# One stage for the chunk tables, the node products and their rows, between the second convolution and the flow

## The edit

The three stages become one, `flow_tables`, with one barrier at its end.

- The products go in 7 rounds, six of 16 blocks and one of 2. One transpose takes four blocks (128 columns of X), straight from X; four transposes fill one bank of PSUM, and one ACT copy takes all 512 columns out. Block j of each four lies on partitions 32j to 32j+31, and its product is made there, with a copy of the weights on these partitions, into bank j of four. ACT copies each bank out, four blocks at a time. PE transposes the next round ahead of the products of this one.
- The table work stays on DVE, now beside the products; POOL clears the sums.
- SP stores each round's rows in two DMAs once ACT has copied them (14 in all), and issues the table DMAs behind them, on the same queue. No engine waits in the stage for the stored rows or for the tables that are read back: POOL waits for the rows ahead of its first gather, SP and DVE for the tables ahead of the first turn that needs them.
- The weights `wpq` are loaded four times, to four groups of 32 partitions (8 loads instead of 2).

```diff
-        block_tables(nc, "blocks", below[1], first[1], jump, col, ones, tab_i, tab_f, off_s, blk_s, less_first_s, loops,
-                     wt, wh, bias_h, wn2_h, ident)
-        node_products(nc, "pq", [(X, C, C, None)], False, [wt["wpq"]], 2 * H, Z, 2 * H, ident)
-        pq_rows(nc, "pqrows", Z, qp_dram, YHF)
+        flow_tables(nc, "tables", below[1], first[1], jump, col, ones, tab_i, tab_f, off_s, blk_s, less_first_s, loops,
+                    wt, wh, bias_h, wn2_h, ident, X, Z, YHF, qp_dram, tables_in, qp_stored)
         flow(nc, go, "flow", s_src, s_dst, s_ea16, qp_dram, bwd_dram, Z, F, wt, ident, col, col2, ones, ones_b,
-             lower_b, upper_b, first[1], jump, ea16_copied, (off_s, blk_s, less_first_s, shared_rows, shared_hot), *by_target)
+             lower_b, upper_b, first[1], jump, ea16_copied, tables_in, qp_stored, (off_s, blk_s, less_first_s, shared_rows, shared_hot), *by_target)
...
-    sp.wait_ge(reread, (len(rows) + 1) * 16)
...
+    G = P // C
+    rounds = [(b, min(G * G, NB - b)) for b in range(0, NB, G * G)]
+
+    def groups(b, n):
+        return [(k, min(G, n - k * G)) for k in range(-(-n // G))]
...
+        pq_p = [own.enter_context(nc.psum_tensor(f"{tag}_pq_p{j}", [P, 512], FP32)) for j in range(G)]
+        turned = [sb1(f"turned{n}", [P, 512]) for n in range(2)]
...
+            to = qp_dram.rearrange("(b p) c -> p b c", p=P)
+            of = by_block(PQ, 2 * H)
+            for r, (b, n) in enumerate(rounds):
+                sp.wait_ge(saved, sum(min(G, m) for _, m in rounds[:r + 1]))
+                sp.dma_start(to[:, b:b + n, 0:H], of[:, b:b + n, H:2 * H]).then_inc(qp_stored, 16)
+                sp.dma_start(to[:, b:b + n, H:2 * H], of[:, b:b + n, 0:H]).then_inc(qp_stored, 16)
             sp.wait_ge(tables, 1)
-            put_tables(sp, tab_i, tab_f, (off_i, blk_i), less_first, (row_off, row_blk), to_row, stored, reread)
+            put_tables(sp, tab_i, tab_f, (off_i, blk_i), less_first, (row_off, row_blk), to_row, stored, tables_in)
...
+            nc.gpsimd.memset(F[:, :], 0.0).then_inc(sums_cleared, 1)
+            nc.gpsimd.memset(PQ[:, NB * 2 * H:NB1 * 2 * H], 0.0).then_inc(sums_cleared, 1)
+            pool.wait_ge(sums_cleared, 2)
...
+            def transpose(r):
+                b, n = rounds[r]
+                for k, m in groups(b, n):
+                    at = (b + k * G) * C
+                    last = nc.tensor.transpose(turned_p[0:m * C, k * P:(k + 1) * P], X[:, at:at + m * C], ident[:, :])
+                last.then_inc(transposed, 1)
+            transpose(0)
+            for r, (b, n) in enumerate(rounds):
+                pe.wait_ge(turned_out, r + 1)
+                if r + 1 < len(rounds):
+                    transpose(r + 1)
+                if r:
+                    pe.wait_ge(saved, sum(min(G, m) for _, m in rounds[:r]))
+                for k, m in groups(b, n):
+                    for j in range(m):
+                        last = nc.tensor.matmul(pq_p[j][:, k * P:(k + 1) * P], turned[r % 2][j * C:(j + 1) * C, k * P:(k + 1) * P],
+                                                wt["wpq"][j * C:(j + 1) * C, :], start=True, stop=True)
+                last.then_inc(multiplied, 1)
...
+            def save(r):
+                b, n = rounds[r]
+                act.wait_ge(multiplied, r + 1)
+                for j in range(min(G, n)):
+                    ks = sum(j < m for _, m in groups(b, n))
+                    if ks == 1:
+                        to, of = PQ[:, (b + j) * P:(b + j + 1) * P], pq_p[j][:, 0:P]
+                    else:
+                        to = PQ[:, b * P:(b + ks * G) * P].rearrange("p (k j w) -> p k j w", j=G, w=P)[:, :, j, :]
+                        of = pq_p[j][:, 0:ks * P].rearrange("p (k w) -> p k w", w=P)
+                    nc.scalar.activation(to, of, ACT.Copy).then_inc(saved, 1)
+            for r, (b, n) in enumerate(rounds):
+                act.wait_ge(transposed, r + 1)
+                wide = min(G, n) * C
+                nc.scalar.activation(turned[r % 2][0:wide, 0:len(groups(b, n)) * P], turned_p[0:wide, 0:len(groups(b, n)) * P],
+                                     ACT.Copy).then_inc(turned_out, 1)
+                if r:
+                    save(r - 1)
+            save(len(rounds) - 1)
...
 
-        (wt["wpq"][:, 0:H], w["L1_gnn_Wf1"][0:C, :]), (wt["wpq"][:, H:2 * H], w["L1_gnn_Wf1"][C:2 * C, :]),
+        *((wt["wpq"][g * C:(g + 1) * C, half * H:(half + 1) * H], w["L1_gnn_Wf1"][half * C:(half + 1) * C, :])
+          for g in range(P // C) for half in range(2)),
...
-def pq_rows(nc, tag, PQ, qp_dram, F):
-
-    PQv = by_block(PQ, 2 * H)
-    with ExitStack() as own:
-        sem = Semaphores(nc, own, tag)
-        stored = sem("stored")
-        cleared = sem("cleared")
-        block = own.enter_context(nc.Block())
-
-        @block.sync
-        def _(sp):
-            to = qp_dram.rearrange("(b p) c -> p b c", p=P)
-            sp.dma_start(to[:, :, 0:H], PQv[:, :, H:2 * H]).then_inc(stored, 16)
-            sp.dma_start(to[:, :, H:2 * H], PQv[:, :, 0:H]).then_inc(stored, 16)
-            sp.wait_ge(stored, 32)
-
-        @block.vector
-        def _(dve):
-            nc.vector.memset(F[:, :], 0.0).then_inc(cleared, 1)
-
-            nc.vector.memset(PQ[:, NB * 2 * H:NB1 * 2 * H], 0.0).then_inc(cleared, 1)
-            dve.wait_ge(cleared, 2)
...
-            shared_turns(sp, loops, load_both)
+            shared_turns(sp, loops, load_both, between=lambda: sp.wait_ge(tables_in, 3 * 16))
...
+            pool.wait_ge(qp_stored, QP_STORES * 16)
...
-            shared_turns(dve, loops, keys, finish)
+            shared_turns(dve, loops, keys, finish, lambda: dve.wait_ge(tables_in, 3 * 16))
...
```

More of the change, by code:

```diff
@@ L87 @@
 COPIES = 2
+QP_STORES = 2 * -(-NB // 16)
 def before(i, u, bufs=2):
@@ L191, in build @@
         pool_weights_in = sem("pool_weights_in")
+        tables_in, qp_stored = sem("tables_in"), sem("qp_stored")
         copies = (dst_copied, copied)
@@ L525, in _, with flow_tables @@
                 last.then_inc(summed, 1)
-def block_tables(nc, tag, below, begin, jump, col, ones, tab_i, tab_f, row_off, row_blk, to_row, loops, wt, wh, bias_h, wn2_h, ident):
+def flow_tables(nc, tag, below, begin, jump, col, ones, tab_i, tab_f, row_off, row_blk, to_row, loops, wt, wh, bias_h, wn2_h, ident,
+                X, PQ, F, qp_dram, tables_in, qp_stored):
     ch, CQ = CHS, table_chunks(CHS) // P
+    G = P // C
+    rounds = [(b, min(G * G, NB - b)) for b in range(0, NB, G * G)]
+    def groups(b, n):
+        return [(k, min(G, n - k * G)) for k in range(-(-n // G))]
     with ExitStack() as own:
@@ L543, in block_tables @@
         blk_i, off_i = sb1("blk_i", [P, 2, CQ], I32), sb1("off_i", [P, 2, CQ], I32)
-        total_p, late_p, turned_p, joined_p = (own.enter_context(nc.psum_tensor(f"{tag}_{n}", [P, 512], FP32))
-                                               for n in ("total_p", "late_p", "turned_p", "joined_p"))
+        total_p, late_p, joined_p, turned_p = (own.enter_context(nc.psum_tensor(f"{tag}_{n}", [P, 512], FP32))
+                                               for n in ("total_p", "late_p", "joined_p", "turned_p"))
+        pq_p = [own.enter_context(nc.psum_tensor(f"{tag}_pq_p{j}", [P, 512], FP32)) for j in range(G)]
+        turned = [sb1(f"turned{n}", [P, 512]) for n in range(2)]
         wf2_t = sb1("wf2_t", [H, H + 1])
-        iotas, halved, totals, vec, tables, stored, reread = (
-            sem(n) for n in ("iotas", "halved", "totals", "vec", "tables", "stored", "reread"))
+        iotas, halved, totals, vec, tables, stored, sums_cleared = (
+            sem(n) for n in ("iotas", "halved", "totals", "vec", "tables", "stored", "sums_cleared"))
+        transposed, turned_out, multiplied, saved = (sem(n) for n in ("transposed", "turned_out", "multiplied", "saved"))
         wf2_turned, wf2_out, joined, wh_out, blank = (sem(n) for n in ("wf2_turned", "wf2_out", "joined", "wh_out", "blank"))
@@ L612, in _ @@
                              start=True, stop=True).then_inc(totals, 1)
-            nc.tensor.transpose(turned_p[0:H, 0:H + 1], wt["wf2"][:, :], ident[0:H + 1, 0:H + 1]).then_inc(wf2_turned, 1)
+            nc.tensor.transpose(joined_p[0:H, 2 * P:2 * P + H + 1], wt["wf2"][:, :], ident[0:H + 1, 0:H + 1]).then_inc(wf2_turned, 1)
+            def transpose(r):
[16 more added lines that the diff above has]
+                last.then_inc(multiplied, 1)
             pe.wait_ge(wf2_out, 1)
@@ L619, in _ @@
         def _(act):
+            def save(r):
[17 more added lines that the diff above has]
+            save(len(rounds) - 1)
+            act.wait_ge(wf2_turned, 1)
+            nc.scalar.activation(wf2_t[:, :], joined_p[0:H, 2 * P:2 * P + H + 1], ACT.Copy).then_inc(wf2_out, 1)
             act.wait_ge(blank, 3)
@@ L622, in _ @@
             nc.scalar.activation(wn2_h[0:H + 1, :], wt["wn2"][:, 0:C], ACT.Copy).then_inc(wh_out, 1)
-            act.wait_ge(wf2_turned, 1)
```

(23 more changed lines are left out.)

## The computation

```python
def flow_network(x, past, future, edge_attr, Wf1, bf1, Wf2, bf2, Wn1, bn1, Wn2, bn2):
    x_p, x_f = x[past], x[future]                        # 400,000 x 32 each
    flow_fwd = concat([x_f, x_p, edge_attr], axis=1)     # 400,000 x 80
    flow_bwd = concat([x_p, x_f, edge_attr], axis=1)
    flow = mlp(concat([flow_fwd, flow_bwd]), Wf1, bf1, Wf2, bf2)
    total = segment_sum(flow, concat([future, past]), 12500)
    return mlp(total, Wn1, bn1, Wn2, bn2)
```

## The kernel as it stood

| What | Value |
|---|---|
| time, median of 3 runs | 16838.04 us (16837.26 to 16844.57) |
| time of the profiled execution | 16838.54 us |
| span of the profiled execution | 16836.8 us |
| share of the span that PE, DVE, ACT, POOL are busy | 61%, 52%, 19%, 72% |
| PE, DVE, ACT busy in 8300 to 8386 us (86 us) | 84.33, 31.51, 21.13 us |
| DVE busy, and DMA share, in 8386 to 8426 us (40 us) | 12.91 us, 0.72 |
| granted PE clock from 8235 to 8426 us | 0.50 |

### Profiler output for the unedited kernel

The page is one execution under the profiler, slowest core; times in us unless marked ns, Lnnn a source line. Parts: engine busy times, 40 slices in busy tenths (PEclk is TensorE's granted clock), DMA queues, the critical chain, the costliest instruction groups (busy, mean ns, idle before and its releaser), DMA issues. The chain is left out here.

```text
span 16836.8 us, 273584 instructions
## 1 busy us (share of the span) xinstructions
PE 10243.6 (61%) x48669; PEld 7826.2 (46%) x48669; DVE 8772.0 (52%) x25769; ACT 3241.0 (19%) x9736; POOL 12055.9 (72%) x12770
## 2 busy tenths in 40 slices
PE   4555555554555545545566666666666777777779
PEld 3444444444444444444444444444444555555558
DVE  5555555556555555555544443344444555555557
ACT  1222222222000000000222222222222222222221
POOL 6777777774777777777277777777777777777770
PEclk6666666666555555555588888888888999999999
DMA  2111111113111111111111111111112333333334
GB/s 42 16 16 16 16 15 15 15 15 73 15 15 15 15 15 15 15 15 15 20 42 43 43 43 43 43 43 43 43 43 46 70 69 69 69 69 69 69 68 130
DMA packets 1865979, 653.60 MB, mean 39 GB/s; under 512 B 1596040, under 2 KB 1696568, under 8 KB 1865146
## 3 DMA queue, kind: packets, MB, share of 16 engines
q0 software_dynamic: 401952, 415.22, 11.2%
q1 hardware_dynamic: 1462072, 236.31, 8.9%
q10 hardware_dynamic: 1922, 1.72, 0.1%
HBM read 535.75 MB, written 149.80 MB: 41 GB/s over the span
## 5 line engine op out<-in xcount | busy, mean ns | idle before, releaser
L1069 PE MATMUL conv_agg<-conv_wx,conv_hot 128*128 128x193 f32 (+1 forms) x12544 | 3980.1, 493 | 3935.9 <-DVE conv_wx L993 3935.9
L1069 PEld LDWEIGHTS conv_agg<-conv_wx,conv_hot 128*128 128x128 f32 x12544 | 3299.5, 310 | 4616.2 <-DVE conv_wx L993 3480.2
L1443 POOL DMA_INDIRECT backward_rows<-flow_bwd,flow_idx x3136 | 3078.9, 982 | 959.2 <-issue 956.1
L959 POOL DMA_INDIRECT conv_rows<-h_rows,conv_srci x3136 | 2959.3, 944 | 1047.3 <-issue 920.9
L1454 POOL DMA_INDIRECT flow_qp<-qp_rows,flow_srci x3136 | 2999.8, 957 | 963.2 <-issue 799.8
L959 POOL DMA_INDIRECT conv_rows<-in_x,conv_srci x3136 | 2963.0, 945 | 993.5 <-issue 940.3
L1652 PE MATMUL flow_hid_p<-flow_qp,ident 128*128 128x512 f32 x1568 | 1071.0, 771 | 1553.9 <-DMA flow_qp<-qp_rows,flow_srci 1552.3
L985 DVE TENSOR_TENSOR Z<-Z,conv_agg 64x193 f32 (+1 forms) x1568 | 518.2, 330 | 2846.1 <-PE conv_agg L1069 2841.3
L1584 ACT ACTIVATE flow_hot_t<-flow_hot_p 128x512 f32<-128x512 f32 x784 | 468.2, 597 | 6055.6 <-PE flow_hot_p L1635 6047.9
L993 DVE TENSOR_TENSOR conv_wx<-conv_rows,conv_wgt_p 128x768 f32<-128x768 f32 (+1 forms) x1568 | 1392.5, 888 | 459.8 <-DMA conv_rows<-h_rows,conv_srci 338.6
L1041 ACT ACTIVATE conv_wgt_p<-conv_logw 128x24 f32<-128x24 f32 (+1 forms) x1568 | 301.5, 192 | 6378.2 <-DVE conv_logw L1020 6378.2
(11 more groups left out here) (319 smaller groups left out, 14548.3 us busy)
## 6 DMA issues: line engine op xcount, KB each, us to landing
Z<-backward_rows SPq DMA_DIRECT2D x334, 264.0 KB, 2.8
bwd_rows<-backward_rows SPq DMA_DIRECT2D x196, 264.0 KB
conv_rows<-in_x,conv_srci POOLq DMA_INDIRECT x3136, 2.4
conv_rows<-h_rows,conv_srci POOLq DMA_INDIRECT x3136, 2.4
flow_qp<-qp_rows,flow_srci POOLq DMA_INDIRECT x3136
backward_rows<-flow_bwd,flow_idx POOLq DMA_INDIRECT x3136
conv_srci<-edges_src SPq DMA_DIRECT2D x1568, 2.0 KB
conv_dsti<-edges_dst SPq DMA_DIRECT2D x1568, 2.0 KB
```

Source lines behind the costliest of these rows:

```text
L959: pool.indirect_dma_start(out=rows[u][:, j, :], out_offset=None, in_=table[:, :], in_offset=bass.IndirectOffsetOnAxis(ap=srci[u][:, j:j + ...
L1069: last = nc.tensor.matmul(agg[u][:, 0:W], hot[u][:, j, :], wx[u][:, j, :], start=(j == 0), stop=(j == T - 1))
L1443: pool.indirect_dma_start(out=bwd_dram[:, :], out_offset=bass.IndirectOffsetOnAxis(ap=idx[u][:, j:j + 1].bitcast(U32), axis=0), in_=bwd[u] ...
```

## Forecast, written ahead of the run

Stages between layer norm and flow were taken as all on the path, 167 us; pipelined, rows land near 42 us, then 5 us tables and barrier, 8 us flow start and a few for loads: 57 us, so 16728 us, range 16712 to 16753.

## Measured

Faster: a run takes 0.65% less time than it did.

The changed kernel took 16736.49 us (median, 16731.5 to 16737.47) against 16841.31 us for the kernel before on the same chips: a ratio of 0.9935, 95% interval 0.9918 to 0.9952. That is 104.8 us less.

A forecast was written before the change was run, and what follows sets the result against it.

The forecast's parts named there:

- the forecast's own rival: Product rounds: if the four row groups did not overlap, the kernel would take 16753 us; no separate chance given.
- The clearing of sums beside the products: Start of the stretch: tables, clearing and most storing run beside the products; the clearing got no time of its own.
- the forecast 10 us: Start of the stretch: 10 us pass before the first round is saved.
- Products on four row groups overlap: PE, each round: four row groups overlap, so 16 products take 2 to 3 us rather than some 7 us.
- two 64-row matmuls that started 0.01 us apart: Sign for the overlap: two matmuls on different rows of the array start 0.01 us apart and end together.
- Without the overlap about 82 us for the stretch: Layer norm to flow: without overlapping row groups a round takes near 10 us, the stretch about 82 us.
- About 5 us for a round of products and 5 us for its stores, which keep pace: Each round of 16 blocks: products and ACT copies about 5 us, its stores also about 5 us, keeping pace.
- 57 us for the whole stretch: Layer norm to first gather: 57 us in place of 167 us, 110 us saved.
- The tables and the barrier behind the stores: After the last rows, near 42 us: tables go out on the same queue, some 5 us with the barrier.
- The flow's own start: Last part before the first gather: 8 us, as in the kernel before.
- the extra few microseconds for loads behind the tables that are read back: Flow's start: a few us more for its loads behind the tables read back.
- A flow slowed in its loops by the new waits: Flow's 784 chunks: each 0.2 us longer, 157 us against 110 gained, giving 16885 us; chance of slower 0.01.

## Afterwards

### Why the prediction was right

The time of 16736.49 us lies in the forecast range of 16712 to 16753 us, 8.5 us above the forecast of 16728 us. One step of the sum failed and cost 10.7 us. Other terms were set 4.5 us too long in all and hid part of that, which is luck. The range also held the forecast's own rival: with products that could not overlap the kernel took 16751.94 us.

- **The main cause.** Tables, products, stores and their barriers ran one behind the other, and now run beside each other with products that are several times faster. The stretch from the layer norm to the flow's first gather went from 167.3 us to 63.2 us, which is the measured gain. With the new products put alone into the kernel before, it was 90.7 us: 76.6 of the 104.1 us come from them, as 98 products and what belongs to them took 28.8 us instead of 105.6 us. The other 27.5 us are the difference: what running tables, products and stores beside each other adds, less a collision that is told below. With the rows stored in one pair behind the products, 21.1 us of the gain were lost.
- **What made the products faster.** Their overlap on the array is the smaller part. With products that could not overlap, and all else changed, the stretch was 71.2 us, 8.0 us longer, and the last product was copied out 14.9 us later. Even then 16 blocks took 6.0 us, 0.37 us a block, at a granted clock of 1.00 (2.4 GHz), against 1.08 us a block in the old loop at 0.50 (1.2 GHz). The clock is not the whole of it: with the new products put in alone, 16 blocks took 4.27 us at 0.50, 0.27 us a block, with the overlap. The rest goes with taking 16 blocks between two waits instead of one. What the wide transposes, the fewer waits and the fewer copies are worth singly was not separated.
- **The clearing of sums beside the products: the step that failed.** The forecast put the clearing, now on POOL, beside the products and gave it no time. But while POOL cleared (10.66 us), DVE's first small operation took 10.92 us instead of 0.21 us, and PE needs its result. With the clearing behind DVE's table work, the same clearing by the same engine cost nothing, and the stretch fell from 63.2 to 52.5 us. So the first round was saved, and its first store sent, 18.8 us into the stretch rather than the forecast 10 us, and 8.1 us without the collision. The Trainium skill, page "SBUF — State Buffer", section "Who interferes with whom", says that DVE and GpSimd share one pair of ports as an exclusive lock, which goes to whichever issues first, and that `tensor_scalar` can need it. The trace agrees that the wait was for the whole clearing: DVE's operation ended 0.2 us behind it, and the clearing took 10.66 us in either place. On the order the trace does not bear it out: the operation that was held up starts 0.05 us ahead of the clearing. The runs show the collision and not the port.
- **Products on four row groups overlap: right.** The forecast took two 64-row matmuls that started 0.01 us apart as the sign that four would overlap, and 2 to 3 us for 16 products. They took 2.09 us at a granted clock of 0.50 (1.2 GHz), but 1.17 us at 1.00 (2.4 GHz), as in four of the six full rounds. Made unable to overlap, by contracting all 128 rows with weights that are zero outside a product's own 32, they took 3.84 us at 1.00. The Trainium skill, page "TensorEngine Tiling (Array Packing)", section "Key Properties", says that such tiles load weights and multiply in parallel; the trace agrees, by 3.84 against 1.17 us.
- **Without the overlap about 82 us for the stretch: too long.** It was 71.2 us, with the collision in it that the forecast lacked. The products one by one ran at 2.4 GHz and not at the 1.2 GHz of the old loop: a round took 6.0 us, not 10 us.
- **About 5 us for a round of products and 5 us for its stores, which keep pace: half right.** The rows went out in 30.1 us, 4.9 us for each full round of 16 blocks. But a round of products took 3.4 us at the higher clock. So the stores did not keep pace: the last of them was issued 11.0 us behind the last copy, and they set the end. The sum did not suffer, as it needed only the slower of the two.
- **57 us for the whole stretch: 63.2 us, and 52.5 us without the collision.** So the other terms were 4.5 us too long. Without the collision the stores were through 38.2 us into the stretch, not 42 us. The tables and the barrier behind the stores, 5 us in the forecast, took 6.3 us there. The flow's own start took 7.9 us, as before the change (8.0 us), without the extra few microseconds for loads behind the tables that are read back. In the changed kernel the tables were ready at 8285.20 us and went out at 8310.31 us, behind the rows; what sending them earlier would give was not run.
- **A flow slowed in its loops by the new waits: no.** From first to last gather it took 7980.7 us before and 7980.4 us after.

### What to carry to other kernels

Where stages that each use one engine or queue stand in a row, look for the one that stays as long however it is cut (here 30 us of stores, in two pieces or in fourteen) and start it as early as its first data allows; the rest can then hide beneath it. An idle engine is a free place for a clearing only if what runs beside it keeps its pace: look for an operation whose length in the trace has become that of its neighbour, and move one of the two to where the other rests. Small products are worth taking many at a time: one wide transpose feeds four blocks, and one wait serves sixteen. Spreading products with 32 rows of contraction over the row groups comes on top of that (8.0 us here, as the stores hid the rest).

### What the runs showed of the hardware that was not expected

- A clearing of 10.66 us by GpSimd held up a VectorE operation of 0.21 us for its whole length. Starting 0.05 us earlier in the trace did not help that operation.
- A busy TensorE did not always have its higher clock. In the old product loop it was busy for 84.33 of 86 us and the granted clock stayed 0.50 (1.2 GHz). In the new rounds the clock was 0.59 on average from 8276 to 8280 us and 1.00 from there to 8292 us, with TensorE busy for 2.07 to 2.40 us of each 4 us, and the same 16 products went from 2.09 to 1.17 us. In the last full round they were back at 2.09 us, at 0.61 on average from 8292 to 8296 us.
- The end of the program, which no run touched, had either clock. From 400 to 420 us behind the flow's last gather the granted clock was 0.50 or 0.53 in two profiles and 0.96 to 1.00 in four. The stretch from that gather to the end took 442.4 and 443.4 us in the two, and 430.0 to 431.6 us in the four.
- A small DMA behind large ones on one queue can be slow to issue: with all rows stored in one pair, the issue of the first table behind them took 14.73 us. In the kernel before, where no stores were ahead of it on the queue, it took 0.39 us:

```profile
8272.12 0.39 SPq L375 DMA_DIRECT2D chunk_tables_i<-blocks_off_i  x1
```

What that issue cost the kernel no run separates.
